# Buffers per batch, reordered norms and projection, and another queue for the maxima in an attention and mixture-of-experts kernel

## The edit

`spl` gets one buffer per batch; the buffers of the third and fourth lie where weight groups 0 and 1 go later, so those loads move behind the packing, and then groups 0, 1, 3 to 7 and `w2` 0 are loaded in one row. `xnt` gets a place per batch. All four first norms and transposes come before the last projections. The fourth batch's projection and its splitting go between the score pieces of the first step. The first transposed piece of the first step is made one step earlier. The transfers of the maxima are issued from ScalarE's queue instead of SyncE's.

```diff
-        xnt = place("xnt", [P, 2, KC, T], F32)
-        spl = place("spl", [P, 2, 3 * 2, 2 * T], BF16)
+        xnt = place("xnt", [P, B, KC, T], F32)
+        spl = [place(f"spl{b}", [P, 3 * 2, 2 * T], BF16) for b in range(2)]
...
+        spl += [nc.alloc_sbuf_tensor_at(f"spl{b}", [P, 3 * 2, 2 * T], BF16, offset=w13_at[b - 2]) for b in (2, 3)]
...
@@ SyncE
-            for g in range(3):
-                load_w13(g)
+            load_w13(2)
...
-            late = list(range(3, 8))
-            for s in range(1, 2 * B + 6):
-                if s <= NU:
-                    u = s - 1
-                    sp.wait_ge(misc_free, MISC["negmax", u] + 1)
-                    sp.dma_start(pack[u // 2][KP:KP + 2, :, 0, u % 2, :], nmt[:, u % 2, :])\
-                      .then_inc(negrow_in[u % 2], 16)
-                if s == 1:
-                    for b in range(B):
-                        sp.wait_ge(packed[b], 16 * N_PACK)
-                    sp.wait_ge(l_ready, B)
-                    sp.wait_ge(v_ready, HT * B)
-                if late:
-                    load_w13(late.pop(0))
-                    if not late:
-                        load_w2(0)
+            for b in range(B):
+                sp.wait_ge(packed[b], 16 * N_PACK)
+            sp.wait_ge(l_ready, B)
+            sp.wait_ge(v_ready, HT * B)
+            for g in (0, 1, 3, 4, 5, 6, 7):
+                load_w13(g)
+            load_w2(0)
+            for s in range(4, 2 * B + 6):
...
@@ GpSimd
-            for b in range(B - 1):
+            for b in range(B):
                 pow_rstd(b, var_ready, rstd_ready)
-                if b == 0:
-                    pool.memset(vz[:, 0::B, :, D:], 1.0).then_inc(v_ones, 1)
+                pool.memset(vz[:, b::B, :, D:], 1.0).then_inc(v_ones, 1)
...
-                if b >= 2:
-                    pool.wait_ge(packed[b - 2], 16 * N_PACK)
...
@@ ScalarE
-                if b >= 2:
-                    act.wait_ge(packed[b - 2], 16 * N_PACK)
...
-                if b + 1 < B:
-                    copy_xt(b + 1)
+                if b == 0:
+                    copy_xt(1)
+                    copy_xt(2)
+                elif b == 1:
+                    copy_xt(3)
...
                 act.activation(nmt[:, u % 2, :], misc[0:2 * HG, 0:P].bitcast(BF16), ACT.Copy).then_inc(misc_free, 1)
+                act.wait_ge(misc_free, MISC["negmax", u] + 1)
+                act.dma_start(pack[u // 2][KP:KP + 2, :, 0, u % 2, :], nmt[:, u % 2, :])\
+                   .then_inc(negrow_in[u % 2], 16)
...
-                if s == 2:
-                    exp_piece(0)
...
-                if s > 1:
-                    exp_piece(STP * (s - 1))
+                exp_piece(STP * (s - 1))
...
@@ TensorE
-            for b in range(B):
-                qk(b)
-                if b + 1 < B:
-                    transpose_x(b + 1)
-                v(b)
+            qk(0)
+            transpose_x(1)
+            transpose_x(2)
+            v(0)
+            qk(1)
+            transpose_x(3)
+            v(1)
+            qk(2)
+            v(2)
...
-                if s == 2:
-                    scores_t(0, 0)
+                if s == 0:
+                    qk(3)
...
                 scores(s, 3)
+                if s == 0:
+                    v(3)
...
-                if s > 1 and proj is None:
+                if s and proj is None:
                     scores_t(s - 1, 0)
...
@@ VectorE
+            moments1(3)
+            norm1(3)
...
-                if b == 0:
-                    moments1(3)
-                    norm1(3)
-
+            for b in range(B - 1):
+                residues(b)
+                values(b)
...
                     row_max(s, p)
+                    if p == 3 and s == 0:
+                        residues(B - 1)
+                        values(B - 1)
```

More of the change, by code:

```diff
@@ L325, in _ @@
                              ones[0:2 * HG, :]).then_inc(packed[b], 16)
-            for g in range(3):
-                load_w13(g)
+            load_w13(2)
             for b in range(B):
-                pair = spl[:, b % 2, :, :]
+                pair = spl[b]
                 for n, (pq, pk) in enumerate(PARTS):
@@ L419, in pow_rstd @@
                                    op=ALU.pow).then_inc(done, 1)
-            for b in range(B - 1):
+            for b in range(B):
                 pow_rstd(b, var_ready, rstd_ready)
-                if b == 0:
-                    pool.memset(vz[:, 0::B, :, D:], 1.0).then_inc(v_ones, 1)
+                pool.memset(vz[:, b::B, :, D:], 1.0).then_inc(v_ones, 1)
             for b in range(B):
                 pool.wait_ge(m_ready, b + 1)
-                if b >= 2:
-                    pool.wait_ge(packed[b - 2], 16 * N_PACK)
-                pool.tensor_tensor(out=spl[:, b % 2, 4:6, :].rearrange("p a n -> p (a n)"),
+                pool.tensor_tensor(out=spl[b][:, 4:6, :].rearrange("p a n -> p (a n)"),
                                    in0=res[:, b % 2, :, :].rearrange("p m t -> p (m t)"),
-                                   in1=spl[:, b % 2, 2:4, :].rearrange("p a n -> p (a n)"),
+                                   in1=spl[b][:, 2:4, :].rearrange("p a n -> p (a n)"),
                                    op=ALU.subtract).then_inc(l_ready, 1)
-                if b == 0:
-                    pow_rstd(B - 1, var_ready, rstd_ready)
-                    for n in range(1, B):
-                        pool.memset(vz[:, n::B, :, D:], 1.0).then_inc(v_ones, 1)
                 pool.wait_ge(xn_ready, HT * (b + 1))
@@ L501, in _ @@
             for s in range(1, NU):
-                if s == 2:
-                    causal_zero(0)
                 if s >= 2:
@@ L506, in _ @@
                     causal_zero(STP * (s - 2) + 2)
-                if s > 1:
-                    causal_zero(STP * (s - 1))
+                causal_zero(STP * (s - 1))
                 if BATCH["project"](s) is not None:
@@ L550, in copy_xt @@
                 act.wait_ge(xt_ps, b + 1)
-                if b >= 2:
-                    act.wait_ge(v_ps, b - 1)
-                act.activation(xnt[:, b % 2, :, :].rearrange("p k t -> p (k t)"), bank(b % 2),
+                act.activation(xnt[:, b, :, :].rearrange("p k t -> p (k t)"), bank(b % 2),
                                ACT.Copy).then_inc(xt_ready, 1)
@@ L559, in _ @@
                 act.wait_ge(qk_ps, b + 1)
-                if b >= 2:
-                    act.wait_ge(packed[b - 2], 16 * N_PACK)
                 for m in range(4):
-                    act.activation(spl[:, b % 2, m // 2, (m % 2) * T:(m % 2 + 1) * T],
+                    act.activation(spl[b][:, m // 2, (m % 2) * T:(m % 2 + 1) * T],
                                    ps[1 + b % 2][:, m * T:(m + 1) * T], ACT.Identity,
                                    bias=b_qk[:, m:m + 1]).then_inc(h_ready, 1)
-                if b + 1 < B:
-                    copy_xt(b + 1)
+                if b == 0:
[3 more added lines that the diff above has]
+                    copy_xt(3)
                 act.wait_ge(r_ready, 4 * (b + 1))
-                act.activation(spl[:, b % 2, 2:4, :].rearrange("p a n -> p (a n)"),
+                act.activation(spl[b][:, 2:4, :].rearrange("p a n -> p (a n)"),
                                res[:, b % 2, :, :].rearrange("p m t -> p (m t)"), ACT.Copy).then_inc(m_ready, 1)
@@ L724, in qk @@
                         mm = pe.matmul(ps[1 + b % 2][:, m * T:(m + 1) * T], w_qk[:, k, m * P:(m + 1) * P],
-                                       xnt[:, b % 2, k, :], start=(k == 0), stop=(k == KC - 1))
+                                       xnt[:, b, k, :], start=(k == 0), stop=(k == KC - 1))
                 mm.then_inc(qk_ps, 1)
@@ L734, in v @@
                     for k in range(KC):
-                        mm = pe.matmul(bank(6 + b % 2)[:, t * C:(t + 1) * C], xnt[:, b % 2, k, t * P:(t + 1) * P],
+                        mm = pe.matmul(bank(6 + b % 2)[:, t * C:(t + 1) * C], xnt[:, b, k, t * P:(t + 1) * P],
                                        w_v[:, k, :], start=(k == 0), stop=(k == KC - 1))
@@ L1106, in _, with residues @@
             norm1(2)
-            for b in range(B):
+            moments1(3)
+            norm1(3)
+            def residues(b):
                 if b >= 2:
@@ L1114, in _, with values @@
                                              scalar=b_qk[:, m:m + 1],
-                                             in1=spl[:, b % 2, m // 2, (m % 2) * T:(m % 2 + 1) * T],
+                                             in1=spl[b][:, m // 2, (m % 2) * T:(m % 2 + 1) * T],
                                              op0=ALU.add, op1=ALU.subtract).then_inc(r_ready, 1)
+            def values(b):
                 dve.wait_ge(v_ps, b + 1)
```

## What the kernel has to compute

```python
x = x + attention(layernorm(x))        # B=4, T=256, C=256, 16 heads of 16, causal softmax
x = x + moe(layernorm(x))              # 64 experts, 8 of them per token, 32 slots per expert

def attention(x):
    q, k, v = split(x @ w_attn + b_attn)
    att = softmax(where(causal, q @ k.T / sqrt(16), -inf))
    return (att @ v) @ w_proj + b_proj
def moe(x):
    wts, idx = top_k(softmax(x @ router_w.T), 8)   # weights made to sum to 1
    # per expert, on the first 32 tokens that chose it:
    y = (silu(x @ w1.T) * (x @ v1.T)) @ w2         # scattered back with the weights
```

## Baseline

| | |
|---|---|
| median of 3 runs | 200.21 us (199.26 to 200.35) |
| the profiled execution's own time | 200.74 us |
| span of its profile | 199.0 us |
| PE (TensorE matmul) busy | 170.2 us (86%) |
| PEld (its weight loads) | 105.2 us (53%) |
| DVE (VectorE) | 128.1 us (64%) |
| ACT (ScalarE) | 88.4 us (44%) |
| POOL (GpSimd) | 70.2 us (35%) |
| granted TensorE clock, mean | 0.958 of full speed |
| share of the span in the chain that ended last | PE 44%, DMA 19%, DVE 16%, ACT 8%, SPq 4%, POOL 3% |

### One profiled run, no edit

How to read it: one execution, slowest core, us unless ns; L and a number is a source line. 1 busy time by engine, 2 the same in 40 slices (tenths; PEclk the granted TensorE clock), 3 DMA queues, 4 the chain that set the end, 5 groups by cost and what they waited for, 6 DMA issues and landing times.

```text
span 199.0 us, 4233 instructions
## 1 busy us (share of the span) xinstructions
PE 170.2 (86%) x1509; PEld 105.2 (53%) x1509; DVE 128.1 (64%) x368; ACT 88.4 (44%) x187; POOL 70.2 (35%) x110
## 2 busy tenths in 40 slices
PE   6699959498599998899899997799999599999960
PEld 2488838244475876577667552245455244654420
DVE  3649812788387897999527727756676446576752
ACT  2124442501655465647694316547456326352210
POOL 1314686250418366449372010714134220321000
PEclk9889999958999999999999999999999979999997
DMA  5998999995823697192195994454676820202005
GB/s 189 299 315 276 215 199 212 216 212 113 282 51 151 218 352 230 19 362 86 47 350 149 321 325 124 112 136 86 179 186 170 236 68 3 69 0 69 0 5 211
DMA packets 16958, 34.06 MB, mean 171 GB/s; under 512 B 2792, under 2 KB 11176, under 8 KB 16936
## 3 DMA queue, kind: packets, MB, share of 16 engines
q1 hardware_dynamic: 16168, 31.14, 54.6%
q0 software_dynamic: 768, 2.62, 5.1%
HBM read 23.92 MB, written 2.36 MB: 132 GB/s over the span
## 4 chain that ended last, share of the span: by engine, by line
PE 44%; DMA 19%; DVE 16%; ACT 8%; SPq 4%; POOL 3%; issue 3%; DVEq 0%; POOLq 0%; ACTq 0%
DMA grow<-xrow,tok_i 8%; PE pair L989 7%; DMA pack<-spl 6%; PE pair L1031 5%; DMA pack<-nmt 4%; PE pair L1052 4%; PE pair L855 4%; PE pair L829 4%; PE pair L724 3%; DVE res L1113 2%; PE pair L803 2%; PE pair L968 2%; DVE nm L1134 2%; PE pair L770 2%; SPq L341 2%
## 5 line engine op out<-in xcount | busy, mean ns | idle before, releaser
L1134 DVE TENSOR_REDUCE nm<-pair 128x2 f32<-128x512 f32 (+1 forms) x48 | 31.8, 686 | 8.6 <-PE pair L770 8.2
L458 POOL TENSOR_SCALAR_AFFINE_SELECT pt<-pt 128x512 f32<-128x512 f32 (+1 forms) x24 | 19.0, 793 | 31.7 <-ACT pt L577 31.5
L577 ACT ACTIVATE pt<-pair 128x1024 f32<-128x1024 f32 x24 | 24.0, 1022 | 10.4 <-PE pair L803 10.1
L989 PE MATMUL pair<-y,onehot 128*128 128x256 bf16 x174 | 27.3, 280 | 0.7 <-DVE y L1317 0.3
L989 PEld LDWEIGHTS pair<-y,onehot 128*128 128x128 bf16 x174 | 14.6, 100 | 15.4 <-issue 13.6
L528 POOL DMA_INDIRECT grow<-xrow,tok_i x16 | 16.0, 999 | 15.4 <-DVE tok_i L1241 9.7
L770 PE MATMUL pair<-pack 96*128 96x256 bf16 (+1 forms) x128 | 20.3, 265 | 0.0
L767 PE MATMUL pair<-causal,id 128*128 128x256 bf16 (+1 forms) x48 | 16.2, 338 | 4.3 <-DVE nm L1134 3.7
L724 PE MATMUL pair<-xnt,w_qk 128*128 128x256 f32 x64 | 16.6, 418 | 3.4 <-ACT xnt L553 3.3
L724 PEld LDWEIGHTS pair<-xnt,w_qk 128*128 128x128 f32 x64 | 13.0, 209 | 6.7 <-ACT xnt L553 4.8
L1313 DVE SCALAR_TENSOR_TENSOR yr<-pair,gate,y 128x256 f32<-128x256 f32 x16 | 7.7, 484 | 13.0 <-ACT y L698 13.0
(11 more groups left out here) (136 smaller groups left out, 312.4 us busy)
## 6 DMA issues: line engine op xcount, KB each, us to landing
w<-in_w SPq DMA_DIRECT2D x16, 768.0 KB, 6.2
w<-in_w SPq DMA_DIRECT2D x16, 384.0 KB, 6.5
pack<-spl SPq DMA_DIRECT2D x16, 256.0 KB
pack<-spl SPq DMA_DIRECT2D x16, 128.0 KB
x_sb<-in_x SPq DMA_DIRECT2D x4, 256.0 KB, 4.3
x_tok<-x_sb SPq DMA_DIRECT2D x32, 32.0 KB
xrow<-rows SPq DMA_DIRECT2D x3, 320.0 KB, 2.7
out<-x_tok SPq DMA_DIRECT2D x3, 256.0 KB, 2.5
```

Of the source, the lines that this page charges most:

```text
L458: pool.affine_select(out=v, in_=v, compare_op=ALU.is_ge, fill=0.0, base=0, pattern=[[0, 4 if j < 2 else 8], [1, P]], channel_multiplier=-1)\
L577: act.activation(pt[:, n % (2 * STP), :], ps[1 + n % 2][:, :], ACT.Exp).then_inc(exp_done, 1)
L989: mm = pe.matmul(bank(t // 2)[:, (t % 2) * C:(t % 2 + 1) * C], onehot[:, g % 2, t * P:(t + 1) * P], y3[:, g % 2, n, :], start=False, stop= ...
L1134: dve.tensor_reduce(nm[:, u % 2, qt, h0:h0 + nh], bank(p % 2).rearrange("q (h k) -> q h k", k=w), AX.X, ALU.max, negate=True).then_inc(max ...
```

## On the chip

Change in run time: +2.4%.

The changed kernel took 205.04 us (median; 204.4 to 209.78) against 200.28 us for the kernel before on the same chip: a ratio of 1.0241, with a 95% interval of 1.0187 to 1.0295. The forecast was 196.7 us. The profiled span went from 199.0 to 203.8 us. Every ratio in this document is taken from the faster of the two states in which executions fall, while a median counts all runs, so that a ratio can differ from the quotient of the two medians beside it.

A forecast was written before the change was run, and what follows sets the result against it. The prediction took the kernel, where the change acts, to be bound by the transfers packing the bfloat16 parts, not by an engine. It summed 200.2 - 3.8 + 0.3 = 196.7 us, with a range of 193.0 to 200.8 us.

The forecast's parts named there:

- The start of the scores: On TensorE, scores begin before the last projection, at about 28 to 29 us instead of 35.65.
- The first row sent at 39.7 us: First score step: the first row of maxima goes out at about 39.7 us instead of 44.97.
- The last batch's projection inside the first step: First score step: takes in 3.7 us of projection matmuls and 2.4 us of DVE work.
- Takes two weight loads out of the queue ahead of the packing: DMA queue before the packing: two weight loads, 1.5 MB, are removed from ahead of it.
- The first row's transfer, estimated at 4 us at a cost of 1.5 us to the gain: First row of maxima: still meets a full queue, about 4 us, giving back about 1.5 us.
- The 3.8 us of gain at the first product: First product with the values: starts near 51.4 us instead of 55.23, 3.8 us earlier.
- No term for the burst: Main sum: seven weight loads in one burst add no time; they appear only in the slower case.
- the second row's transfer left as it was: Second row of maxima: waited 4.25 us in the kernel before; the sum gives it no change of its own.
- the way to be slower: Rows sent into the load burst: 2 us too long each, 6 us over three steps, 202.5 us; slower 0.14.
- Let the gain carry to the end: Steps after the first product: paced by their own matmuls and maxima, so the 3.8 us gain stays.
- The issues on ScalarE, 0.3 us: ScalarE: eight transfer issues, about 0.6 us each, cost perhaps 0.3 us in all on the path.

## Afterwards

### Why the prediction was wrong

**Main cause.** The change made the kernel 4.8 us slower (205.04 against 200.28 us) because seven weight loads and a `w2` load, 5.9 MB, go out in one burst just when small transfers on TensorE's path have to get through. A row of maxima of 8 KB, sent at 52.14 us into that burst (412 GB/s from 52 to 58 us), took 6.66 us to land; TensorE stood idle 4.30 us, and its granted clock averaged 0.56 from 58 to 64 us (before: 1.00). With the same loads sent one per step, each after that step's row had landed, the row took at most 2.64 us and the kernel 199.68 us against 199.57 before (ratio 1.008, from 1.0036 to 1.0124, instead of 1.0241). The 0.8% that was left went when the fourth batch's packing was also sent only after the first row (ratio 0.998, from 0.9936 to 1.0025). With the burst kept, moving other things did not help: putting the transposed piece back gave 1.022, holding back the fourth batch's packing gave 1.0418, and in both the burst held the third row instead, for 6.92 and 6.48 us.

**The start of the scores: right.** Forecast for 28 to 29 us, measured 28.75 (before: 35.65).

**The first row sent at 39.7 us: nearly right.** It was 41.19, so 3.8 of the 5.3 us of gain came. The last batch's projection inside the first step cost about what was put down (3.51 us on TensorE's path for 3.7, and 2.23 on VectorE's for 2.4).

**"Takes two weight loads out of the queue ahead of the packing": true, and worth nothing.** The forecast did not ask when the parts are ready. The packing now starts at 15.70 us instead of 15.26, and the freed time stayed empty: 159 and 140 GB/s from 10 to 22 us, where before it was 336 and 227. From 28 to 46 us the packing runs at 214 to 221 GB/s in both kernels, and it ends when it ended before, although its last transfer is issued at 41.32 instead of 42.81 us: the loads that wait for it start at 48.85 us, in the kernel before at 49.15. This end is what the new order ran into.

**The first row's transfer, estimated at 4 us at a cost of 1.5 us to the gain: the step of the sum that failed first.** It took 6.65 us, and TensorE waited 4.48 us for it. The forecast did not work out the 1.5 us. Sent at 44.97 (before), 41.19 (changed), 40.12 (paced loads), 41.22 (paced, other queue) or 42.47 us (piece back), it was there for TensorE at 49.17, 47.89, 47.71, 48.06 and 48.93 us. The packing set the landing, not the time of sending: whenever it was sent between 40.1 and 45.0 us, the row landed within about 1 us of the last of the packing, so sending earlier could bring no more than about 1 us. Only when the fourth batch's packing was held back did a row sent at 40.23 land by 42.29 us. The estimate had taken the length of one transfer out of a row of before, as if that were a constant; what was constant was the end of the traffic around it. The 3.8 us of gain at the first product did not come even without the burst: with the loads paced it started at 56.36 us, not 51.4, and with the packing held back as well at 53.44.

**No term for the burst, and the second row's transfer left as it was: the step that turned the sign.** The forecast named the burst only as the way to be slower, at 2 us for each of three rows, 202.5 us (196.7 and 6 make 202.7). TensorE had to wait for only one row of those sent into the burst, held for 6.66 us against 4.25 before. The first product's 61.38 instead of 55.23 us are 2.60 us of later sending (52.14 instead of 49.54), after the wait for the first row, 2.41 us of longer transfer, and 1.14 us of matmuls behind its landing, at the lower clock. The mechanism deserved the main term and not the tail: in the kernel before a row already took 4.25 us behind a single load of 768 KB, and seven of them were being put there.

**"Let the gain carry to the end": right, but what carried was a loss.** The first product is 6.15 us late, the last copy of attention results (113.56 against 107.12 us) 6.44 us late, the span 4.8 us longer. Some 1.6 us came back behind that, in the experts' part, where the longest gather in the chain took 5.80 us instead of 7.23.

**The issues on ScalarE, 0.3 us: no effect that could be measured.** With paced loads ScalarE's queue gave a ratio of 1.008 and SyncE's 1.0031, with overlapping intervals.

The Trainium skill, "Trainium Kernel Development and Optimization", section Key Constraints, says that transfers issued from the SP, ACT and POOL queues all run on the same 16 DMA engines and interleave, and that several issuing engines save issue time only. The runs agree: the first row was there at 47.71 us from ScalarE's queue and at 48.06 from SyncE's.

The Trainium skill, "DMA: Bandwidth & Descriptors", section Queues, rings and completion order, says that a DMA engine takes turns between its queues packet by packet. It also says that the semaphore increment of a transfer lands only after every earlier write of that engine, across its queues. By the first rule alone a row in a queue of its own would slip through the loads, and it did not (6.66 us in the burst, at most 2.06 with the packing held back); the second rule would fit a delay. Which step of the path holds the row up, no run here shows.

**What stays open.** With the burst and the meeting with the packing both removed the ratio is 0.998 (0.9936 to 1.0025), so the new order may still hold a gain or a loss of some tenths of a per cent. How much of the loss at the end is the half clock and how much the waits was not separated. How much the burst costs by itself is known poorly: put into the kernel before, with the rows in ScalarE's queue, it gave 200.71 to 207.26 us in four runs, against a median of 198.52 before.

### What to carry to other kernels

Before a bulk transfer is moved, list the small transfers on the critical path (the chain of work that sets the time) that will be in flight with it: one of 8 KB took 6.66 us beside 412 GB/s and at most 2.64 us when the loads were gated on its landing, and a queue of its own did not protect it. The time at which such a transfer lands is not "sent plus a constant": look in the trace for what it has to outlast, and if that ends at a fixed time, sending earlier gains nothing. Taking bytes out of a busy queue helps only if the work behind them is ready at that moment.

### What the runs showed of the hardware

- A row of 8 KB landed in at most 2.06 us with the packing held back (DMA share 0.46 from 40 to 46 us), in 6.4 to 7.6 us when sent at 40.1 to 42.5 us beside packing at 216 to 223 GB/s, and in 6.5 to 6.9 us when sent 3 to 9 us into a burst of eight loads at over 410 GB/s. Sent 0.12 us behind the start of a shorter burst it took 4.38 us, and 8.6 us into that burst 5.59 us. The packing moved about half the bytes per second of the loads, both had a DMA share of 1.0 or more, and both delayed the row: the share showed this, the GB/s did not.
- The SyncE and the ScalarE queue were equal in this: 6.80 and 7.55 us for the first row beside the packing, sent at 41.22 and 40.12 us and landing 0.35 us apart.
- The granted clock was 0.50, the level of 1.2 GHz, from 40 to 46 us in the kernel before and in the changed one, after a stretch in which TensorE had been busy 3.36 of 6 us. At that level the same four transposed-score matmuls took 1.04 us instead of 0.61, and 32 products with the values 2.39 to 2.79 us instead of 1.44 to 1.51. In the changed kernel the clock averaged 0.56 from 58 to 64 us, after a stretch in which TensorE had been busy 2.54 of 6 us, waiting for the second row; in the kernel before it was 1.00 there, after 4.34 of 6 us. So the wait was paid twice, once idle and once in the matmuls behind it.
